# A two-layer graph network on one core: a running sum kept in PSUM, and three groups of rows gathered before they are projected

## The chip, the core and the metric

One core of a Trainium2 chip runs the whole program. The metric is the device time of one execution in microseconds (us). Lower is better. Engine names are those of the profile: PE is TensorE (matmuls), DVE is VectorE, ACT is ScalarE, POOL is GpSimd, SP is SyncE. A "q" behind a name (SPq, ACTq) is the queue of that engine when it issues a DMA.

## What is computed

Two layers over the same graph of N = 12500 nodes with 96 features and E = 400000 edges, sorted by destination. Cut to what matters:

```python
# layer 0, then x = layernorm(x + layer0(x))
message = concat([x[src], x[dst], edge_feat]) @ W_msg + b_msg
message = relu(message);  message = gamma * (message - mean) * rsqrt(var + eps) + beta   # mean, var over all edges
agg = segment_sum(message, dst)
out0 = agg + node_feat
# layer 1, then x = layernorm(x + layer1(x))
e = relu(concat([h[src], h[dst]]) @ Wm1 + bm1) @ Wm2 + bm2
m = segment_sum(e * drop_mask, dst)
out1 = relu(concat([h, m]) @ Wu1 + bu1) @ Wu2 + bu2
```

The mean and variance of layer 0's messages need, over all edges, the sum of the messages and the sum of their squares. The second is what the first half of the change moves.

## The kernel before

**Tiling.** Edges are cut into G = 125 groups of 3200. A group has STEPS = 5 steps of ST = 5 tiles of 128 edges, so a layer has 625 steps and 3125 tiles. Nodes are 100 tiles of 125 rows, handled in NCH = 20 chunks of 5.

**Projection first, gather after.** The product `x[src] @ W` is made once per node (round 0 of `project`: load a chunk `xs`, transpose it on PE into `xT`, multiply, copy to `u_st` on ACT, store into the DRAM table `source_rows`). Then POOL gathers projected rows by source index with one indirect DMA per tile of 128 edges (L629, into `grows`). POOL's loop starts only when the whole table is stored: it waits for `u_out` (L619). In each step it waits for `idx_in[j]`, the index tile that SP loads.

**SP's queue in layer 0.** For each step SP waits for the five gathers (`gathered[j]`), writes them to the DRAM tensor `gathered_queue` (`enqueue`, L415), and two steps later waits for that write and loads the next group's indices (`load_indices`, L406). In the first 20 groups SP also loads one chunk of `x_all` and writes zeros to two chunks of `sums`, behind each group.

**What runs beside the gathers of layer 0.** Round 1 of `project` (ACT loads `xs` and stores `dest_rows`), then a statistics pass over the edge attributes, then layer 0's own loop, which reads the queue back three steps ahead (`dequeue`, ACT) and so starts with a stock of gathered groups. In one step of that loop PE does five products and sums, DVE adds the product to the gathered rows (L1485, `pre<-ps,pre`), ACT takes relu (L1135) and squares (L1140), DVE adds the squares to `acc_sq` (L1474, function `add_squares`), and DVE makes the one-hot matrix of a later step (L1436, from the iota row kept in PSUM bank 1, `iota_ps`). `dequeue` of a slot waits for `msg_added`, the semaphore of `add_squares`. In the first 100 groups DVE also adds node features (L1448 to L1450).

**Between and after.** When layer 0 has ended come the coefficients, the normalisation of the nodes and round 2 of `project` with the table of layer 1. Then POOL gathers again and layer 1 reads `grows` directly. The last part updates the nodes.

`acc_sq` is a tile of 128 x 480 fp32 in SBUF, `pre` too. The line that matters:

```python
nc.vector.tensor_tensor(acc_sq[:, :], acc_sq[:, :], pre[:, j, :], ALU.add).then_inc(msg_added, 1)
```

Of the kernel before, what the change touches and what calls it, by code (L numbers as in the profile page):

```python
# [6 lines left out]
I32 = mybir.dt.int32  # L7
ALU = mybir.AluOpType
# [3 lines left out]
P = 128  # L12
# [4 lines left out]
def build_gnn(nc, x, src, dst, edge4, factors, W_node, b_node, g_node, beta_node, W_edge, b_edge, g_edge,  # L17
# [29 lines left out]

# [29 lines left out]
    with ctx:  # L77
# [54 lines left out]
        x_all = sb("x_all", [NP, NT * C])  # L132
        h_all = sb("h_all", [NP, NT * C])
        xs = [sb(f"xs{b}", [NP, CHC]) for b in range(2)]
        xT = [sb(f"xT{b}", [C1, CH * NP]) for b in range(2)]
        u_st = [sb(f"u_st{b}", [NP, CHC]) for b in range(2)]
# [11 lines left out]
        idx = sb("idx", [P, STEPS, ST], I32)  # L148
        grows = sb("grows", [P, STEPS, STC])
# [23 lines left out]
        iota_ps = ps[:, 1, 0:P]  # L173
        NW = TG // TR
# [10 lines left out]
        zero_w, zero_in, param_in, dst_in, xall_in = (sem(n) for n in ("zero_w", "zero_in", "param_in", "dst_in", "xall_in"))  # L185
# [20 lines left out]
        a_he, a_relu, a_bn, a_turn, a_mv = (sem(n) for n in ("a_he", "a_relu", "a_bn", "a_turn", "a_mv"))  # L206
        xn_scaled, xn_added, xn_done = (sem(n) for n in ("xn_scaled", "xn_added", "xn_done"))

        class EdgeSems:


            def __init__(self, k):
# [11 lines left out]
                self.turn = sem(f"turn{k}")  # L224
# [30 lines left out]
        norm_bnd, norm_turn, norm_agg, norm_eps, norm_root, norm_inv, norm_scaled, norm_done = (  # L255
            sem("norm_" + n) for n in ("bnd", "turn", "agg", "eps", "root", "inv", "scaled", "done"))
# [11 lines left out]
        N_PARAMS = len(PARAMS) - 1 + len(COLUMNS)  # L268
# [89 lines left out]

        def load_x(eng, c, b):
            eng.dma_start(xs[b][:, :], x_v[:, bass.ds(c * CHC, CHC)]).then_inc(xs_in[b], 16)  # L360
# [11 lines left out]
        def _(sp):  # L372
            for b in range(2):
                load_x(sp, b, b)
            sp.dma_start(*PARAMS[0]).then_inc(wa_in, 16)

            def store_u(k, c, i, b):

                sp.wait_ge(u_ready, NCH * k + c + 1)
                sp.dma_start(srows_v[k][:, bass.ds(c * CHC, CHC)], u_st[b][:, :]).then_inc(u_out[b], 16)  # L380
# [9 lines left out]
            for j in range(STEPS):  # L390
                sp.dma_start(idx[:, j, :], src_v[0:1, :, j * ST:(j + 1) * ST].rearrange("a p t -> (a p) t"))\
# [5 lines left out]
            sp.dma_start(proj_w[0][C:C1, 0:2 * C], zeros[0:1, 0:2 * C]).then_inc(zero_w, 16)  # L397
            sp.dma_start(proj_w[1][C:C1, 0:C], zeros[0:1, 0:C]).then_inc(zero_w, 16)
# [13 lines left out]
            def enqueue(i, j, more):  # L412

                sp.wait_ge(gathered[j], 16 * ST * (i + 1))
# [1282 lines left out]
```

## Time and profile before

| | us |
|---|---|
| median of 3 runs | 8495.26 (8476.35 to 8498.5) |
| the profiled execution, its time | 8513.02 |
| its span | 8511.3 |
| POOL busy in it | 6041.2 (71%) |
| PE busy in it | 7019.3 (82%) |
| first gather starts | 89.77 |
| last gather of layer 0 starts | 4141.77 |
| first gather of layer 1 starts | 4434.89 |

The profiled execution is 17.8 us above the median of the three runs. Busy shares are averages over stages with different limits. The chain that ended last is the place to begin, and then the stages one by one.

### The profile page before, as it was taken

How to read it: one execution, taken by the hardware profiler on the slowest of the kernel's cores; microseconds unless marked ns; L12 is line 12 of the kernel's file. 1: busy time of each engine (PE TensorE's matmuls, PEld its weight loads, DVE VectorE, ACT ScalarE, POOL GpSimd, SP SyncE). 2: the span in 40 equal slices, each digit the busy share in tenths (PEclk: the TensorE clock that was granted, in tenths of full speed). 3: DMA queues.
4: the chain of work that ended last, by engine and by line, in shares of the span. 5: the costliest groups of instructions: out<-in, count | busy, mean ns of one | idle time of the engine just before them, and what ended most of it. 6: DMA issues, size and time to landing. Idle time of an engine off the chain costs nothing.

```text
span 8511.3 us, 193724 instructions
## 1 busy us (share of the span) xinstructions
PE 7019.3 (82%) x67398; PEld 6687.1 (79%) x67398; DVE 3534.0 (42%) x7738; ACT 3331.1 (39%) x5408; POOL 6041.2 (71%) x6268
## 2 busy tenths in 40 slices
PE   6777799999987878777758888888888888888886
PEld 6566699999987777777658888888788888888886
DVE  2799966666653333333432222222222222222223
ACT  3677766666653443434332222222222222222223
POOL 4777777777777777777317777777777777777771
PEclk9999999999987777777659999999999999989997
DMA  4443355555544444444323333333333333333332
GB/s 138 126 111 101 87 145 149 149 148 150 149 135 122 121 120 119 120 120 121 94 83 82 84 83 83 83 83 83 83 83 83 83 83 83 83 82 84 83 83 84
DMA packets 801578, 890.42 MB, mean 105 GB/s; under 512 B 394030, under 2 KB 696542, under 8 KB 801542
## 3 DMA queue, kind: packets, MB, share of 16 engines
q1 hardware_dynamic: 433140, 388.34, 15.7%
q0 software_dynamic: 200000, 307.60, 15.2%
q10 hardware_dynamic: 168402, 194.03, 8.0%
q8 instruction: 20, 0.33, 0.0%
q14 instruction: 16, 0.13, 0.0%
HBM read 679.86 MB, written 209.45 MB: 104 GB/s over the span
## 4 chain that ended last, share of the span: by engine, by line
POOL 62%; issue 25%; DMA 9%; PE 1%; ACT 1%; SPq 1%; DVE 1%; POOLq 1%; ACTq 0%; DVEq 0%
POOL grows L629 62%; DMA grows<-source_rows,idx 3%; DMA idx<-in_src 2%; DMA dest_rows<-v_st 2%; DMA y_ch<-h_rows 1%; DMA gathered_queue<-grows 1%; DMA xs<-in_x 1%; SPq L415 0%; POOLq L620 0%; ACT xs L1196 0%; PE ps L667 0%; PE ps L651 0%; ACT u_st L1196 0%; DVE r L1315 0%; POOLq L627 0%
## 5 line engine op out<-in xcount | busy, mean ns | idle before, releaser
L629 POOL DMA_INDIRECT grows<-source_rows,idx x6250 | 6038.6, 966 | 2301.3 <-issue 1959.2
L765 PE MATMUL ps<-hm,onehot 128*128 128x97 f32 (+1 forms) x12500 | 1784.5, 294 | 319.4 <-ACT hm L1135 319.3
L765 PEld LDWEIGHTS ps<-hm,onehot 128*128 128x128 f32 x12500 | 1646.6, 208 | 344.4 <-ACT hm L1135 344.0
L875 PE MATMUL ps<-onehotT,win 128*96 128x128 bf16 x9375 | 1142.0, 236 | 663.7 <-DMA grows<-source_rows,idx 615.0
L875 PEld LDWEIGHTS ps<-onehotT,win 128*96 128x96 bf16 x9375 | 970.9, 136 | 734.4 <-issue 428.3
L1502 DVE TENSOR_TENSOR hm<-ps,pre 128x480 f32<-128x480 f32 x625 | 411.3, 658 | 2550.6 <-PE ps L885 2537.9
L877 PE MATMUL ps<-ident,grows 128*96 128x128 f32 x6250 | 1425.8, 314 | 0.0
L1095 ACT COPY onehotT<-ps 128x640 bf16<-128x640 bf16 x1252 | 859.2, 686 | 1290.9 <-PE ps L757 1262.4
L1436 DVE TENSOR_TENSOR onehot<-ps,rel 128x640 f32<-128x640 f32 x1254 | 1030.2, 822 | 312.9 <-PE ps L765 308.8
L1218 ACT ACTIVATE heT<-ps 96x640 f32<-96x640 f32 x625 | 437.5, 700 | 1806.6 <-PE ps L877 1790.0
L1065 ACT ACTIVATE heT<-ps,cols 96x640 f32<-96x640 f32 x1251 | 963.2, 790 | 189.0 <-DVE ea L1383 165.7
L1135 ACT ACTIVATE hm<-pre 128x480 f32<-128x480 f32 x625 | 377.3, 604 | 1419.6 <-issue 980.1
L783 PE MATMUL ps<-wc,heT 97*128 97x96 f32 x6250 | 912.9, 298 | 0.0
L877 PEld LDWEIGHTS ps<-ident,grows 128*96 128x96 f32 x6250 | 878.9, 184 | 0.0
L725 PE MATMUL ps<-eaT,we_blk 108*96 108x128 bf16 (+1 forms) x6255 | 784.6, 277 | 95.6 <-ACT heT L1065 94.3
L783 PEld LDWEIGHTS ps<-wc,heT 97*128 97x128 f32 x6250 | 834.2, 210 | 9.6
L885 PE MATMUL ps<-wm,heT 97*128 97x96 f32 x6250 | 833.9, 283 | 0.0
L885 PEld LDWEIGHTS ps<-wm,heT 97*128 97x128 f32 x6250 | 801.8, 203 | 0.0
L725 PEld LDWEIGHTS ps<-eaT,we_blk 108*96 108x96 bf16 (+1 forms) x6255 | 603.9, 163 | 205.7 <-ACT heT L1065 143.4
L1485 DVE TENSOR_TENSOR pre<-ps,pre 128x480 f32<-128x480 f32 x625 | 407.9, 653 | 685.5 <-PE ps L787 682.9
L757 PE MATMUL ps<-ident_b,onehot 128*128 128x128 bf16 x6260 | 596.1, 230 | 72.8 <-ACT eaT L1062 42.1
L1474 DVE TENSOR_TENSOR acc_sq<-acc_sq,pre 128x480 f32<-128x480 f32 x625 | 408.9, 654 | 534.3 <-ACT pre L1140 531.8
(163 smaller groups left out, 5671.0 us busy)
## 6 DMA issues: line engine op xcount, KB each, us to landing
gathered_queue<-grows SPq DMA_DIRECT2D x625, 240.0 KB
pre<-gathered_queue ACTq DMA_DIRECT2D x625, 240.0 KB
pre<-in_edge_attr SPq DMA_DIRECT2D x625, 240.0 KB
grows<-source_rows,idx POOLq DMA_INDIRECT x6250
idx<-in_src SPq DMA_DIRECT2D x1250, 2.5 KB
eas<-in_edge_attr ACTq DMA_DIRECT2D x251, 50.0 KB
source_rows<-u_st SPq DMA_DIRECT2D x40, 234.4 KB
win_ld<-dest_rows ACTq DMA_DIRECT2D x126, 72.0 KB
```

The costliest lines, as they stand in the source:

```text
L629: pool.indirect_dma_start(out=grows[:, j, t * C:(t + 1) * C], out_offset=None, in_=srows[k], in_offset=bass.IndirectOffsetOnAxis(ap=idx[:, ...
L725: last = nc.tensor.matmul(in_bank(bank, t), we_blk[0:rows_, r, :], eaT[0:rows_, b, q * P:(q + 1) * P], start=True, stop=True)
L757: last = nc.tensor.transpose(flat_b[:, at:at + P], high[:, t * P:(t + 1) * P], ident_b[:, :])
L765: last = nc.tensor.matmul(ps[:, 6, 0:WIDTH[k]], onehot[:, j, t * P:(t + 1) * P], hm[:, j, t, 0:WIDTH[k]], start=False, stop=(j == STEPS - ...
L783: nc.tensor.matmul(ps[:, 2 + j % 2, t * C:(t + 1) * C], heT[:, j, t * P:(t + 1) * P], wc1[:, :], start=(t == 0), stop=False)
L875: nc.tensor.matmul(o, win[:, m * C:(m + 1) * C], onehotT[:, j, t * P:(t + 1) * P], start=(m == 0), stop=False)
L877: last = nc.tensor.matmul(o, grows[:, j, t * C:(t + 1) * C], ident[:, :], start=False, stop=True)
L885: last = nc.tensor.matmul(ps[:, 7, t * C:(t + 1) * C], heT[:, j, t * P:(t + 1) * P], wm2[:, :], start=True, stop=True)
L1065: return nc.scalar.activation(heT[0:C, j, :], flat[0:C, bank * BANK:bank * BANK + ST * P], ACT.Relu, bias=cols[:, BE:BE + 1])
L1095: nc.scalar.copy(onehotT[:, j, :], flat_b[:, 2 * bank * BANK:2 * bank * BANK + ST * P]).then_inc(s.T_copied, 1)
L1218: nc.scalar.activation(heT[0:C, j, :], flat[0:C, at:at + ST * P], ACT.Relu).then_inc(s.H_relu, 1)
L1436: nc.vector.tensor_tensor(onehot[:, j, :].rearrange("p (t w) -> p t w", w=P), iota_ps.unsqueeze(1).to_broadcast([P, ST, P]), rel[:, bass.d ...
```

## The change

**The sum of squares.** `acc_sq` stays only as scratch space of the set-up. The running sum is now `sq_ps`, 4 x 96 columns of PSUM bank 1 beside the iota row. Since a bank has room for 384 columns there, a step's 480 columns are added in two instructions, the second onto the first 96 columns again, with a wait of DVE on its own semaphore between them; `msg_added` counts two per step.

**The first three groups.** SP first loads `idx_first`, the indices of groups 0 to 2. POOL gathers 75 tiles of raw rows of `x` into `x_all` (free at that time), before it waits for `u_out`. After round 0, PE and ACT treat them as 15 further chunks: transpose, copy, multiply by the same weights, copy back into `x_all`, and ACT writes them to `gathered_queue`. POOL's loop of layer 0 then starts at group 3. The `x_all` and zero chunks on SP's queue move from groups 0 to 19 to groups 8 to 27. Chunk slots in `xT` and `u_st` grow from 125 to 128 columns or rows. A few semaphores are merged (`turn`, `param_in`).

```diff
         iota_ps = ps[:, 1, 0:P]
+        SQ = ST - 1
+        sq_ps = ps[:, 1, P:P + SQ * C]
...
+            for j in range(STEPS):
+                sp.sem_inc(stored[j], 16 * EARLY)
+            sp.dma_start(idx_first[:, :, :], src_v[0:EARLY, :, :].rearrange("g p t -> p g t")).then_inc(wa_in, 16)
             for b in range(2):
                 load_x(sp, b, b)
             sp.dma_start(*PARAMS[0]).then_inc(wa_in, 16)
...
-            with sp.Fori(0, NCH) as i:
+            with sp.Fori(EARLY, FILL) as i:
                 queue_group(i)
-
-                sp.dma_start(x_all[:, bass.ds(i * CHC, CHC)], x_v[:, bass.ds(i * CHC, CHC)]).then_inc(xall_in, 16)
+            with sp.Fori(FILL, FILL + NCH) as i:
+                queue_group(i)
+
+                sp.wait_ge(first_out, 16 * NE)
+                c = i - FILL
+                sp.dma_start(x_all[0:NP, bass.ds(c * CHC, CHC)], x_v[:, bass.ds(c * CHC, CHC)]).then_inc(xall_in, 16)
...
+            pool.wait_ge(wa_in, 32)
+            for g in range(EARLY):
+                for j in range(STEPS):
+                    for t in range(ST):
+                        tile = g * TG + j * ST + t
+                        pool.indirect_dma_start(
+                            out=x_all[:, tile * C:(tile + 1) * C], out_offset=None, in_=x,
+                            in_offset=bass.IndirectOffsetOnAxis(ap=idx_first[:, g, j * ST + t:j * ST + t + 1], axis=0))\
+                          .then_inc(first_rows[g], 16)
             for k in range(2):
                 for b in range(2):
                     pool.wait_ge(u_out[b], 16 * (NCH // 2) * (k + 1))
-                with pool.Fori(0, G) as i:
+                LOADS = (1 - EARLY, G - EARLY + 1)[k]
+                with pool.Fori(EARLY * (1 - k), G) as i:
...
+            def transpose_first(e):
+                pe.wait_ge(first_rows[e // STEPS], 16 * TG)
+                pe.wait_ge(xT_ready, NCH + e)
...
+            def store_first(e):
+                act.wait_ge(proj_done, NCH + e + 1)
+                g, j = divmod(e, STEPS)
+                converted = x_all[:, e * STC:(e + 1) * STC]
+                nc.scalar.copy(converted, ps[:, 2 + 3 * (e % 2), 0:STC]).then_inc(u_ready, 1)
+                act.wait_ge(u_ready, NCH + e + 1)
+                act.dma_start(queue[g:g + 1, :, j * STC:(j + 1) * STC].rearrange("a p n -> (a p) n"), converted)\
+                   .then_inc(first_out, 16)
...
             def add_squares(n, j):
                 dve.wait_ge(msg_squared, n + 1)
-                after(dve, msg_added, n)
-                nc.vector.tensor_tensor(acc_sq[:, :], acc_sq[:, :], pre[:, j, :], ALU.add).then_inc(msg_added, 1)
+                after(dve, msg_added, 2 * n)
+                nc.vector.tensor_tensor(sq_ps, sq_ps, pre[:, j, 0:SQ * C], ALU.add).then_inc(msg_added, 1)
+                dve.wait_ge(msg_added, 2 * n + 1)
+                nc.vector.tensor_tensor(sq_ps[:, 0:C], sq_ps[:, 0:C], pre[:, j, SQ * C:], ALU.add).then_inc(msg_added, 1)
```

How the instructions stand on two engines. On POOL, from the last set-up instruction to the loop of layer 0, before (x25 is the body of the loop, one group):

```order
L599 MEMSET carry 128x128
L600 MEMSET carry_all 128x1
L620 UNCONDITIONAL_BRANCH
L620 ISA
L629 DMA grows<-source_rows,idx 128x96 x25
L620 REGISTER_ALU
L620 COMPARE_AND_BRANCH
```

and after the change:

```order
L615 MEMSET carry 128x128
L616 MEMSET carry_all 128x1
L638 DMA x_all<-in_x,idx_first 128x96 x75
L646 UNCONDITIONAL_BRANCH
L646 ISA
L655 DMA grows<-source_rows,idx 128x96 x25
L646 REGISTER_ALU
L646 COMPARE_AND_BRANCH
```

The 75 early gathers stand ahead of the loop and ahead of its wait for the table. On DVE, in layer 0's loop, steps 2 and 3 of a group, before:

```order
L1436 TENSOR_TENSOR onehot<-ps,rel 128x640
L1485 TENSOR_TENSOR pre<-ps,pre 128x480
L1474 TENSOR_TENSOR acc_sq<-acc_sq,pre 128x480
L1435 REGISTER_ALU
L1436 ISA
L1436 TENSOR_TENSOR onehot<-ps,rel 128x640
L1485 TENSOR_TENSOR pre<-ps,pre 128x480
L1474 TENSOR_TENSOR acc_sq<-acc_sq,pre 128x480
```

and after the change:

```order
L1551 TENSOR_TENSOR pre<-ps,pre 128x480
L285 REGISTER_ALU
L1538 TENSOR_TENSOR ps<-ps,pre 128x384
L1539 REGISTER_ALU
L1540 TENSOR_TENSOR ps<-ps,pre 128x96
L1499 REGISTER_ALU
L1500 ISA
L1500 TENSOR_TENSOR onehot<-ps,rel 128x640
L1551 TENSOR_TENSOR pre<-ps,pre 128x480
```

The order on DVE is the same; one addition with two SBUF inputs has become two with one SBUF and one PSUM input. On ACT, at the end of round 0, before:

```order
L991 COPY u_st<-ps 125x480 x2
L1046 CAST base_f<-base_i 1x125
L1047 CAST rel<-onehot 128x3125
L1049 CAST ident_b<-ident 128x128
L360 DMA xs<-in_x 125x480 x2
```

and after the change, the last two of the 15 new chunks and what follows them:

```order
L1074 COPY xT<-ps 96x640
L1080 COPY x_all<-ps 128x480
L1082 DMA gathered_queue<-x_all 128x480
L1080 COPY x_all<-ps 128x480
L1082 DMA gathered_queue<-x_all 128x480
L1110 CAST base_f<-base_i 1x125
L1111 CAST rel<-onehot 128x3125
L1113 CAST ident_b<-ident 128x128
L369 DMA xs<-in_x 125x480 x2
```

Round 1's first loads now stand behind the 15 chunks on ACT's queue.

## Rows read from the trace of the kernel before

**Rows 1.** The page: span, busy time by engine, chain that ended last.
```profile
span 8511.3 us, 193724 instructions
...
PE 7019.3 (82%) x67398; PEld 6687.1 (79%) x67398; DVE 3534.0 (42%) x7738; ACT 3331.1 (39%) x5408; POOL 6041.2 (71%) x6268
...
POOL 62%; issue 25%; DMA 9%; PE 1%; ACT 1%; SPq 1%; DVE 1%; POOLq 1%; ACTq 0%; DVEq 0%
```

**Rows 2.** Windows by stage: window, us, busy time (count) by engine, clock, DMA.
```profile
10.00:84.00 74.00, 63.99 (x293) 59.63 (x291) 0.00 (x0) 23.49 (x38) 0.00 (x0) 1.00 0.32 117
...
1090.00:2400.00 1310.00, 1299.90 (x16242) 1272.18 (x16242) 851.54 (x1786) 885.65 (x1512) 1006.72 (x995) 1.00 0.55 149
2600.00:4100.00 1500.00, 1186.32 (x10942) 1134.41 (x10941) 565.56 (x1135) 603.29 (x1023) 1145.59 (x1162) 0.75 0.44 120
...
4435.00:8342.00 3907.00, 3239.94 (x31416) 3168.91 (x31417) 983.14 (x1623) 869.32 (x1249) 2954.59 (x3124) 0.92 0.32 83
```

**Rows 3.** Timeline of POOL where layer 0's gathers end: start, us, instruction, [idle before].
```profile
4141.77 0.94 POOL L629 DMA_INDIRECT grows<-source_rows,idx  x1 [0.30 <-issue]
4434.89 0.95 POOL L629 DMA_INDIRECT grows<-source_rows,idx  x1 [292.18 <-DMA idx<-in_src]
```

**Rows 4.** Groups by line, POOL, 280:1080, 1087:4143.7 and 4430:8345: count, busy, mean ns, idle.
```profile
L629 POOL DMA_INDIRECT grows<-source_rows,idx x638 | 605.8, 950 | 194.6 <-issue 186.0 <-DMA idx<-in_src 8.5
...
L629 POOL DMA_INDIRECT grows<-source_rows,idx x2347 | 2340.8, 997 | 715.9 <-issue 695.8 <-DMA idx<-in_src 20.1
...
L629 POOL DMA_INDIRECT grows<-source_rows,idx x3125 | 2955.8, 946 | 1244.9 <-issue 950.3 <-DMA idx<-in_src 294.6
```

**Rows 5.** Timeline of all engines, 1500 to 1506 us, gathers and DVE alone.
```profile
1500.76 0.65 DVE L1474 TENSOR_TENSOR acc_sq<-acc_sq,pre 128x480 f32<-128x480 f32 x1
1500.88 1.34 POOL L629 DMA_INDIRECT grows<-source_rows,idx  x1 [0.30 <-issue]
...
1501.80 0.26 DVE L1449 TENSOR_TENSOR x_all<-x_all,h_all  x1 [0.22 <-DVE h_all L1448]
...
1502.29 0.83 DVE L1436 TENSOR_TENSOR onehot<-ps,rel 128x640 f32<-128x640 f32 x1
...
1502.53 0.94 POOL L629 DMA_INDIRECT grows<-source_rows,idx  x1 [0.30 <-issue]
...
1504.60 0.65 DVE L1474 TENSOR_TENSOR acc_sq<-acc_sq,pre 128x480 f32<-128x480 f32 x1
...
1505.03 1.03 POOL L629 DMA_INDIRECT grows<-source_rows,idx  x1 [0.30 <-issue]
```

**Rows 6.** Windows of tile acc_sq, DVE: us, busy (count of steps), clock, DMA.
```profile
1300.00:1700.00 400.00, 68.53 (x105) 1.00 0.55 149
...
3000.00:3400.00 400.00, 40.88 (x63) 0.76 0.44 120
```

**Rows 7.** One line, L1485: durations, first and last start.
```profile
L1485 DVE TENSOR_TENSOR pre<-ps,pre x625: 587/657/660, 1087.7 to 4156.3; 128x480 f32<-128x480 f32 x157
```

**Rows 8.** The chain that ended last, 60 to 92 us, its pieces in order.
```profile
64.55 6.24 DMA xs<-in_x
...
84.67 3.88 DMA source_rows<-u_st
...
89.77 1.13 POOL grows L629
```

**Rows 9.** Timeline, start of the kernel: the first transposes wait for the weights.
```profile
7.17 1.25 PE L651 MATMUL ps<-ident,xs 125*96 125x125 f32 x5 [7.17 <-DMA proj_w<-in_L_gnn_W_msg]
```

**Rows 10.** Timeline of round 0: transposes of a chunk, and of the next but one.
```profile
9.28 1.25 PE L651 MATMUL ps<-ident,xs 125*96 125x125 f32 x5 [0.86 <-ACT xT L988]
...
15.47 1.25 PE L651 MATMUL ps<-ident,xs 125*96 125x125 f32 x5
```

**Rows 11.** Groups by line, POOL, 100:300: idle time by what ended it.
```profile
L629 POOL DMA_INDIRECT grows<-source_rows,idx x144 | 139.8, 971 | 61.2 <-issue 42.4 <-DMA idx<-in_src 18.8
```

**Rows 12.** Timeline of ACT and its queue after round 0.
```profile
109.40 0.30 ACT L1046 CAST base_f<-base_i 1x125 f32<-1x125 int32 x1 [24.76 <-DMA onehot<-in_dst]
```

More of the change, by code:

```diff
@@ L46, in build_gnn @@
     NR = N + P
+    EARLY = 3
+    FILL = 8
+    NE = EARLY * STEPS
+    assert CH == ST and EARLY * TG <= NT
     PARTS = 3
@@ L129, in build_gnn @@
         DST, COUNT, FIRST, DUMP, OFF, TO = range(6)
-        x_all = sb("x_all", [NP, NT * C])
+        x_all = sb("x_all", [P, NT * C])
         h_all = sb("h_all", [NP, NT * C])
         xs = [sb(f"xs{b}", [NP, CHC]) for b in range(2)]
-        xT = [sb(f"xT{b}", [C1, CH * NP]) for b in range(2)]
-        u_st = [sb(f"u_st{b}", [NP, CHC]) for b in range(2)]
+        xT = [sb(f"xT{b}", [C1, CH * P]) for b in range(2)]
+        u_st = [sb(f"u_st{b}", [P, CHC]) for b in range(2)]
         v_st = [sb(f"v_st{b}", [NP, CH, PARTS, C], BF16) for b in range(2)]
@@ L679, in project, with project_first @@
                 project_chunk(r, *LAST)
-            project(0)
+            def transpose_first(e):
+                pe.wait_ge(first_rows[e // STEPS], 16 * TG)
+                pe.wait_ge(xT_ready, NCH + e)
+                for j in range(CH):
+                    tile = e * ST + j
+                    last = nc.tensor.transpose(in_bank(0, j, C, P), x_all[:, tile * C:(tile + 1) * C], ident[:, :])
+                last.then_inc(xs_T, 1)
+            def project_first(e):
+                pe.wait_ge(xT_ready, NCH + e + 1)
+                pe.wait_ge(u_ready, NCH + e - 1)
+                for j in range(CH):
+                    last = nc.tensor.matmul(ps[:, 2 + 3 * (e % 2), j * C:(j + 1) * C], xT[e % 2][0:C, j * P:(j + 1) * P],
+                                            proj_w[0][0:C, 0:C], start=True, stop=True)
+                last.then_inc(proj_done, 1)
+            project(0)
+            for e in range(NE):
+                transpose_first(e)
+                if e:
+                    project_first(e - 1)
+            project_first(NE - 1)
             pe.wait_ge(base_cast, 1)
-            pe.wait_ge(u_ready, NCH)
+            pe.wait_ge(u_ready, NCH + NE)
             nc.tensor.matmul(ps[:, 7, 0:G], ones[0:1, 0:P], base_f[:, :], start=True, stop=True).then_inc(base_bc, 1)
             pe.wait_ge(param_in, 16 * N_PARAMS)
-            pe.wait_ge(zero_w, 32)
             pe.wait_ge(repeat_ready, 1)
@@ L1044, in _ @@
                 if r == 0:
+                    for e in range(NE):
+                        copy_first_T(e)
+                        if e:
+                            store_first(e - 1)
+                    store_first(NE - 1)
                     act.wait_ge(dst_in, 32)
@@ L1519, in edges @@
                     dve.wait_ge(xT_ready, 3 * NCH)
+                else:
+                    nc.vector.memset(sq_ps, 0.0)
                 link(nc.vector.tensor_copy(iota_ps, iota_i[:, :]))
@@ L1592, in general_tile @@
                     own(nc.vector.tensor_tensor(u, message, message, ALU.mult))
-                    own(nc.vector.tensor_tensor(acc_sq[:, 0:C], acc_sq[:, 0:C], u, ALU.add))
+                    own(nc.vector.tensor_tensor(sq_ps[:, 0:C], sq_ps[:, 0:C], u, ALU.add))
                 dve.wait_ge(gen_t, by(T_STEPS, k, t, T_STEPS[k]))
@@ L1624, in message_sums @@
                      y_scaled, c + 1)
-                step(nc.vector.tensor_tensor(y_ch[b][:, :], y_ch[b][:, :], x_all[:, bass.ds(c * CHC, CHC)], ALU.add), y_added, c + 1)
+                step(nc.vector.tensor_tensor(y_ch[b][:, :], y_ch[b][:, :], x_all[0:NP, bass.ds(c * CHC, CHC)], ALU.add), y_added, c + 1)
                 for j in range(CH):
```

94 lines of the change are left out of this document (50 added, 44 removed).

## The prediction, made before the changed kernel was run

> **What bounds the kernel now.** I read the chain that ended last first, since busy shares mix stages: PE is busy for 82% of the span and POOL for 71%, yet 62% of the chain is POOL's gathers and 25% "issue" [rows 1]. In layer 1's stretch 3125 gathers take 2955.8 us of busy time and 950.3 us of idle time that nothing but "issue" ends (the 294.6 us beside it is the wait between the layers): (2955.8 + 950.3) / 3125 = 1.250 us per gather [rows 4]. POOL does one gather after another at its own pace. So the reader should see the kernel as four pieces on POOL: nothing until 89.77 us [rows 8], layer 0's gathers until 4141.77 + 0.94 = 4142.7, 292 us without any, layer 1's gathers [rows 3], and a tail.
>
> Is layer 0 bound by its gathers too? Its own loop starts at 1087.7 us [rows 7], with a stock. From 1090 to 2400 us PE is busy for 1299.9 of 1310 us at full clock [rows 2] and a step takes 400 / 105 = 3.81 us [rows 6]; a step's five gathers take 6.4. The loop catches up, and from 2600 us on it waits: PE is busy 1186 of 1500 us at a granted clock of 0.75 [rows 2], a step takes 400 / 63 = 6.35 us [rows 6], and the last step's addition starts at 4156.3 [rows 7], 14 us behind the last gather. The end of layer 0 follows its gathers.
>
> **What layer 0's gathers cost over their bare pace.** From 89.8 to 4142.7 us are 4052.9 us for 3125 gathers. At 1.250 us they would take 3906.2. The surplus of 146.7 us I split by the groups by line. From 280 to 1080 us, beside the statistics pass, a gather takes 950 ns, in layer 1 it takes 946, and beside layer 0's loop 997, over 2347 gathers [rows 4]: 2347 x 51 ns = 120 us. The timeline shows which gathers are long: one that starts 0.12 us behind the start of `acc_sq<-acc_sq,pre` takes 1.34 us, one that starts 0.43 us behind it takes 1.03; each is longer by about what was left of the addition. The gather at 1502.53 starts 0.24 us into L1436 and takes 0.94, the bare time [rows 5]. L1474 has two SBUF inputs, L1436 and L1485 read one from PSUM. A further 18.8 us in 100 to 300 us is idle time until an index tile landed, against 0.3 us of it for a normal gap, so some 17 us are stalls [rows 11]. The last 10 us are spread thin.
>
> The Trainium skill says the same of the ports ("SBUF — State Buffer", section "Who interferes with whom"): a VectorE instruction with two SBUF inputs holds the read interface that GpSimd needs, one with a single SBUF input does not; rows 5 agree with it. The same section infers that descriptor generation needs only the write interface, so that a `tensor_tensor` would not hold a gather up; the 1.34 us of rows 5 speak against that for a gather that reads its indices from SBUF, and by that sentence the first half of the change would give nothing (a rival below).
>
> **Part 1, the sum in PSUM.** It removes 625 of L1474. The two additions that replace it have the form of L1485, ps and pre in. If they leave POOL alone as L1485 does, the 120 us go. Bounds: 0 (they hold POOL as before) and 120; I take 120, since L1485 is the nearest row, same engine, operation and kinds of input. Their own price: 480 columns take about 0.65 us, 96 columns 0.26, a wait of DVE on itself 0.22 [rows 5], so by interpolation 384 columns take 0.55 and the pair 0.55 + 0.22 + 0.26 = 1.03 us, 0.38 more per step. On DVE the one-hot of two steps ahead is queued behind them, and ACT's `dequeue` waits for them, three steps ahead. DVE is busy 851.5 of 1310 us in the fast stage [rows 2], 65%; with 0.38 of 3.81 us more it is 75%. PE covers it there; later the waiting for gathers covers it. In the end it costs at most one step's 0.4 us.
>
> **Part 2, three groups early.** 75 gathers leave the loop: 75 x 1.250 = 93.8 us. They run ahead of the table instead. PE's first transpose, which waits for the same weights as POOL now does, starts at 7.17 us [rows 9]; the index load ahead of them in SP's queue adds a little. I take 7.5 us. Then the early gathers end at 7.5 + 93.8 = 101.3. The table was complete at 88.6 [rows 8], so the loop starts at 101.3 instead of 89.8, if round 0 is not held up by more than 12.7 us. Round 0 lives on its loads, 6.24 us for a pair [rows 8], and the DMA engines are 32% busy (the share is the number before the last in [rows 2]). Layer 1's stretch, gathers and all its other traffic together, has a share of 0.32 too [rows 2], so a stream of gathers adds less than that. I take half of it, 0.16 x 6.24 = 1 us per pair, 10 us in all, and the table is complete at about 98.6, still ahead of 101.3. The bound on the other side: each pair doubled, 10 x 6.2 = 62 us, table at 151, loop start at 151. Part 2 is then worth 93.8 - 11.5 = 82 us, and between 32 and 84.
>
> **What is moved, and its cover.** PE and ACT get 15 chunks. In round 0 chunks follow each other by (15.47 - 9.28) / 2 = 3.1 us when data are there [rows 10]: 15 x 3.1 = 46 us. Ten of them can follow round 0 from about 95 to 126 us, five need group 2's rows and end near 141. ACT stood idle for 24.76 us until 109.4 before [rows 12], so round 1 and all behind it move by some 32 us, and layer 0's loop starts near 1120. The cover is the stock: the loop may use (3931 - 1120) / 625 = 4.5 us per step before it, not POOL, ends layer 0 (3931 is worked out below); it needs 3.81, and with part 1's addition fully exposed 4.19. It catches up near 2850 us instead of near 2500. SP's 20 chunks of `x_all` and zeros move to groups 8 to 27, to 257 up to about 885 us; the loop needs them at 1120. They leave the stretch in which round 1 loads, so I take the index stalls at 8 instead of 17 us, between 0 and 17: 9 us gained. The longer PE and ACT queues of the set-up carry nothing else that ends late.
>
> **The sum.** 120 + 82 + 9 = 211 us. As a check by the other way: 101.3 + 3050 x 1.250 = 3913.8, plus 8 of stalls and 10 of rest is 3932 for the end of layer 0's gathers, 4142.7 - 3932 = 211. The stretch between the layers, layer 1 (all its DVE additions read PSUM already, and its gathers take 946 ns) and the tail move as they are. For the profiled execution 8513.0 - 211 = 8302; the median of the runs lies 17.8 us below the profile, so 8495.3 - 211 = 8284. If the spread of the runs comes from how often gathers meet L1474, the gain on the runs is smaller than in the profile; that is in the range.
>
> **Rivals.** (a) *The additions still hold POOL*, because it is the DVE instruction as such or its SBUF read that matters: only 91 us are gained, 8404. Against it, the gather of 0.94 us inside L1436 [rows 5] and 946 ns in a layer full of such instructions [rows 4]. (b) *The early gathers choke round 0*: the table comes at up to 151 us, up to 50 us lost, 8334. For it, round 0 is bound by DMA latency; against it, an engine share of 0.32. (c) *Slower: the loop becomes the bound.* If the DVE pair, its wait and the later start lengthen a step of layer 0 to 5.0 us, its last addition starts at 1120 + 3125 = 4245 instead of 4156.3, 89 us later: 8584. It decides from (4156 - 1120) / 625 = 4.86 us per step for slower than before. Against it: PE at 3.81 and DVE at 2.9 us of work per step. (d) *The two halves net to nothing*, the table and the additions both bad and the stalls doubled: about 8495.
>
> **Chances.** Forecast 0.80, (a) 0.07, (b) 0.08, (c) 0.03, (d) 0.02. The predicted time is 8284. The low end takes all stalls and rest away (18 us) and the spread of the runs (the lowest is 19 below the median): 8250. The high end takes in (b): 8335. (a) and (c) stay out, with (d) 0.12 in all. A measurement of this kernel can tell about 0.3% from no change. Faster by more than that: 0.95 (forecast, a, b); within 0.3%: 0.02; slower: 0.03.
>
> **What would show it.** In the changed kernel: the mean gather beside layer 0's loop at 946 to 950 ns; the 75 early gathers from about 7.5 to 101 us without gaps; the first gather from the table near 101 us and the last of layer 0 near 3932; round 1's first loads near 141 us; layer 0's loop from about 1120, the granted clock falling from 1.00 near 2850 us; 292 us between the layers as before. Wrong would be: gathers of 1.0 us and more beside `ps<-ps,pre`, a table that lands behind the early gathers, or PE busy without gaps up to the end of layer 0.

## The result, and the profile after

| | before | changed |
|---|---|---|
| median of the runs | 8496.5 us (4 runs, 8476.4 to 8498.5) | 8299.0 us (4 runs, 8295.6 to 8303.8) |
| profiled execution | 8513.0 us | 8299.3 us |
| first gather | 89.8 us | 10.1 us |
| first gather from the table | 89.8 us | 103.9 us |
| end of layer 0's gathers | 4142.7 us | 3935.3 us |
| first, end of layer 1's gathers | 4434.9, 8343.4 us | 4227.5, 8128.5 us |

The ratio is 0.9773 (95% interval 0.9756 to 0.979): 197.6 us less by the medians. The forecast was 8284, with a gain of 211; the time lies 15 us above it and inside the range of 8250 to 8335.

The page of the changed kernel answers to [rows 1]:

```profile
span 8297.5 us, 195868 instructions
...
PE 6897.9 (83%) x67623; PEld 6573.3 (79%) x67623; DVE 3658.6 (44%) x8363; ACT 3341.9 (40%) x5438; POOL 5917.7 (71%) x6268
...
POOL 65%; issue 26%; DMA 6%; ACT 1%; PE 1%; DVE 1%; POOLq 1%; SPq 0%; ACTq 0%; DVEq 0%
```

DVE is busy 125 us longer in a shorter span, and it costs nothing: POOL and its "issue" still make up 91% of the chain, DVE 1%. POOL is busy 124 us less for the same 6250 gathers.

The groups by line on POOL, in the order of 10 to 101, 280 to 1110, 1115 to 3936.5 and 4200 to 8135 us, answer to [rows 4]:

```profile
L638 POOL DMA_INDIRECT x_all<-in_x,idx_first x73 | 69.0, 946 | 28.6 <-issue 22.0 <-DMA proj_w<-in_L_gnn_W_msg 6.6
...
L655 POOL DMA_INDIRECT grows<-source_rows,idx x662 | 629.1, 950 | 201.8 <-issue 198.4 <-DMA idx<-in_src 3.4
...
L655 POOL DMA_INDIRECT grows<-source_rows,idx x2253 | 2134.2, 947 | 686.6 <-issue 674.8 <-DMA idx<-in_src 11.9
...
L655 POOL DMA_INDIRECT grows<-source_rows,idx x3125 | 2948.9, 944 | 1244.3 <-issue 949.4 <-DMA idx<-in_src 294.9
```

The third row is the one that matters: 947 ns beside layer 0's loop, where it was 997. The last is as telling in another way: in layer 1, which no edit touches, a gather takes 944 ns instead of 946. Why one gather does not suffer and another did is in the timeline, here of DVE and POOL near 1305 us (the counterpart of [rows 5]):

```profile
1304.87 0.56 DVE L1538 TENSOR_TENSOR ps<-ps,pre 128x384 f32<-128x384 f32 x1
...
1305.03 0.94 POOL L655 DMA_INDIRECT grows<-source_rows,idx  x1 [0.30 <-issue]
```

The gather starts 0.16 us into the PSUM addition, with 0.40 us of it left, and takes the bare 0.94. The same timeline at the places where the early gathers, the table's gathers and the 15 new chunks meet:

```profile
10.13 1.12 POOL L638 DMA_INDIRECT x_all<-in_x,idx_first  x1 [6.64 <-DMA proj_w<-in_L_gnn_W_msg]
...
101.42 0.94 POOL L638 DMA_INDIRECT x_all<-in_x,idx_first  x1 [0.30 <-DMA source_rows<-u_st]
102.67 0.94 POOL L638 DMA_INDIRECT x_all<-in_x,idx_first  x1 [0.30 <-issue]
103.92 0.94 POOL L655 DMA_INDIRECT grows<-source_rows,idx  x1 [0.30 <-issue]
...
143.94 0.56 ACT L1080 COPY x_all<-ps 128x480 f32<-128x480 f32 x1 [1.57 <-PE ps L719]
...
144.99 0.31 ACTq L369 DMA_DIRECT2D xs<-in_x  x1
```

POOL goes from the last early gather to the first from the table after a normal gap of 0.30 us. The windows by stage, to be read with [rows 2]:

```profile
10.00:84.00 74.00, 55.74 (x255) 51.42 (x253) 0.00 (x0) 21.21 (x34) 55.88 (x60) 1.00 0.47 141
...
1130.00:2400.00 1270.00, 1264.40 (x15828) 1237.64 (x15826) 898.18 (x2076) 858.75 (x1475) 961.28 (x1013) 1.00 0.58 153
...
2740.00:2760.00 20.00, 19.97 (x249) 19.55 (x248) 14.64 (x35) 14.06 (x25) 15.12 (x17) 1.00 0.58 151
2760.00:2780.00 20.00, 16.30 (x184) 15.71 (x183) 10.48 (x26) 10.25 (x19) 15.12 (x17) 0.90 0.50 132
```

PE runs without gaps until 2760 us, then it has caught up with the gathers, and the granted clock falls from 1.00. In round 0 the early gathers add 0.15 to the share of the DMA engines (0.32 before), and PE, which waits for the loads, is busy 55.7 instead of 64.0 us of 74.

### The profile page after: what moved, and what is told of

It reads as the page before. It is cut to its first block, busy times and chain, and to the rows that moved or that the text cites. A ratio compares the mean times of both kernels' runs of the same rounds, so it can differ in the third digit from the quotient of the medians.

```text
span 8297.5 us, 195868 instructions
## 1 busy us (share of the span) xinstructions
PE 6897.9 (83%) x67623; PEld 6573.3 (79%) x67623; DVE 3658.6 (44%) x8363; ACT 3341.9 (40%) x5438; POOL 5917.7 (71%) x6268
## 3 DMA queue, kind: packets, MB, share of 16 engines
q0 software_dynamic: 200000, 307.60, 17.8%
## 4 chain that ended last, share of the span: by engine, by line
POOL 65%; issue 26%; DMA 6%; ACT 1%; PE 1%; DVE 1%; POOLq 1%; SPq 0%; ACTq 0%; DVEq 0%
POOL grows L655 64%; DMA grows<-source_rows,idx 2%; DMA dest_rows<-v_st 2%; DMA idx<-in_src 2%; POOL x_all L638 1%; DMA y_ch<-h_rows 1%; POOLq L646 0%; ACT xs L1261 0%; SPq L427 0%; ACT u_st L1261 0%; PE ps L693 0%; PE ps L991 0%; DVE r L1379 0%; POOLq L653 0%; ACT v_st L1041 0%
## 5 line engine op out<-in xcount | busy, mean ns | idle before, releaser
L655 POOL DMA_INDIRECT grows<-source_rows,idx x6175 | 5844.2, 946 | 2180.7 <-issue 1861.9
L811 PE MATMUL ps<-hm,onehot 128*128 128x97 f32 (+1 forms) x12500 | 1723.8, 288 | 220.3 <-ACT hm L1200 220.0
L811 PEld LDWEIGHTS ps<-hm,onehot 128*128 128x128 f32 x12500 | 1590.5, 202 | 237.4 <-ACT hm L1200 236.9
L829 PE MATMUL ps<-wc,heT 97*128 97x96 f32 x6250 | 876.6, 290 | 0.0
L829 PEld LDWEIGHTS ps<-wc,heT 97*128 97x128 f32 x6250 | 799.5, 203 | 8.7
L803 PEld LDWEIGHTS ps<-ident_b,onehot 128*128 128x128 bf16 x6260 | 471.3, 106 | 90.4 <-issue 75.1
```

What stands on the lines that cost most here:

```text
L655: pool.indirect_dma_start(out=grows[:, j, t * C:(t + 1) * C], out_offset=None, in_=srows[k], in_offset=bass.IndirectOffsetOnAxis(ap=idx[:, ...
L803: last = nc.tensor.transpose(flat_b[:, at:at + P], high[:, t * P:(t + 1) * P], ident_b[:, :])
L811: last = nc.tensor.matmul(ps[:, 6, 0:WIDTH[k]], onehot[:, j, t * P:(t + 1) * P], hm[:, j, t, 0:WIDTH[k]], start=False, stop=(j == STEPS - ...
L829: nc.tensor.matmul(ps[:, 2 + j % 2, t * C:(t + 1) * C], heT[:, j, t * P:(t + 1) * P], wc1[:, :], start=(t == 0), stop=False)
```

## The experiments

All kernels below were measured beside the kernel before, on several chips; its median on them was 8491 to 8516, so ratios are the numbers to compare across sets. For single terms I use the profiles and a quantity that I call the **surplus**: the time from layer 0's first gather to the end of its last, less 3125 times the mean interval of layer 1's gathers in the same profile. For the changed kernel that is 3935.3 - 10.1 - 3125 x 1.2483 = 24 us, for the kernel before 4142.7 - 89.8 - 3125 x 1.2507 = 144 us.

**Same kernels again.** Neither is edited; this asks how far one profile stands for the others.

> The changed kernel itself, unaltered, beside the others of this set on one chip. In the first set its neighbour with an extra PSUM-fed addition took 8318, and the kernel before 8512 instead of 8496. If that is the chip, the changed kernel takes 8310 to 8318 here and before 8505 to 8515; if it is the extra addition, 8299 to 8303. Bare gathers of layer 1 were 944 ns in three profiles and 947 in three others: if that belongs to the program, this one shows 944 again.

> The kernel before, once more, for a second profile. The first had 144 us of layer 0 above bare gathers and 947 ns per bare gather. Theory (both vary from one execution to the next): the surplus lies in 110 to 150, and the time is 8513 plus its difference from 144 and minus 16 if the bare gather is 944 ns. Rival (both belong to the program): 144 and 947 again, 8511 to 8515.

```profile
L655 POOL DMA_INDIRECT grows<-source_rows,idx x3125 | 2955.9, 946 | 1245.1 <-issue 950.3 <-DMA idx<-in_src 294.8
```
```profile
L629 POOL DMA_INDIRECT grows<-source_rows,idx x3125 | 2948.9, 944 | 1244.1 <-issue 949.8 <-DMA idx<-in_src 294.3
```

These are layer 1's gathers in the second profile of the changed kernel and of the kernel before. The two have changed places: 946 now for the changed kernel (profiled time 8315.9; median 8315.9, ratio 0.9765 [0.9752, 0.9779]), 944 for the kernel before (8488.3). The interval differs by 2.5 ns, and 6250 gathers make 16 us of it; the changed kernel's two profiles differ by 16.6. So it differs between two executions of one kernel and is no effect of the edit. From here on I compare profiles of one pace. At 946 ns the change is worth 8513.0 - 8315.9 = 197.1 us, at 944 ns 8488.3 - 8299.3 = 189.0. The 213.7 us between the first two profiles hold some 16 us that are no effect of the change.

**The sum in PSUM alone**, in the kernel before (the lines that set up, clear and read the sum change with it and are left out):

```diff
-                after(dve, msg_added, n)
-                nc.vector.tensor_tensor(acc_sq[:, :], acc_sq[:, :], pre[:, j, :], ALU.add).then_inc(msg_added, 1)
+                after(dve, msg_added, 2 * n)
+                nc.vector.tensor_tensor(sq_ps, sq_ps, pre[:, j, 0:SQ * C], ALU.add).then_inc(msg_added, 1)
+                dve.wait_ge(msg_added, 2 * n + 1)
+                nc.vector.tensor_tensor(sq_ps[:, 0:C], sq_ps[:, 0:C], pre[:, j, SQ * C:], ALU.add).then_inc(msg_added, 1)
```

> The kernel before with the first half alone: the sum of squares in PSUM, no early gathers. Theory (an addition with two SBUF inputs holds up gathers that start under it, and nothing else of the sum matters): the mean gather beside layer 0's loop falls from 997 to 946-950 ns, the time lies 80 us (early start) and about 8 us (index stalls) above the changed kernel's 8299, so 8387. Rival 1 (any addition on DVE holds a gather up, the gain is all from the early start): mean gather near 997 ns or more, time near 8497. Rival 2 (the halves are not additive, each gives most of the gain): below 8350.

```profile
L631 POOL DMA_INDIRECT grows<-source_rows,idx x2345 | 2226.9, 950 | 715.4 <-issue 694.3 <-DMA idx<-in_src 21.0
```

Median 8401.8, ratio 0.9867 [0.9851, 0.9884]. Beside layer 0's loop (1090 to 4032 us) a gather takes 950 ns and the surplus is 32 us. At the pace of 946, which this profile had, it is 8513.0 - 8398.9 = 114.1 us faster than the kernel before. Part 1 is worth nearly what was forecast when it stands alone.

**The three early groups alone**: the changed kernel with the one addition in SBUF put back. It ran twice, in different sets. The lines left out are those of the experiment before, turned round.

```diff
-                after(dve, msg_added, 2 * n)
-                nc.vector.tensor_tensor(sq_ps, sq_ps, pre[:, j, 0:SQ * C], ALU.add).then_inc(msg_added, 1)
-                dve.wait_ge(msg_added, 2 * n + 1)
-                nc.vector.tensor_tensor(sq_ps[:, 0:C], sq_ps[:, 0:C], pre[:, j, SQ * C:], ALU.add).then_inc(msg_added, 1)
+                after(dve, msg_added, n)
+                nc.vector.tensor_tensor(acc_sq[:, :], acc_sq[:, :], pre[:, j, :], ALU.add).then_inc(msg_added, 1)
```

> The changed kernel with the sum of squares back in SBUF, one addition per step: the second half alone. Theory: gathers beside layer 0's loop take 985 to 1012 ns on average, the time is 8299 plus 105 to 120, so 8404 to 8419, and its runs scatter by some 20 us as those of before did (8476 to 8498), since how often a gather starts under an addition changes from run to run; the changed kernel's scatter by 8. Rival (the early start gives all): 8299 to 8310. Rival (scatter has another cause): the runs agree within 8 us.

> The kernel with early gathers and the sum back in SBUF, once more, for a second profile of the same program. Its first profile had 98 us of layer 0 above bare gathers (24 to 28 with the sum in PSUM) and was the fastest of four runs, 8371 against 8388 to 8396. Theory (how often a gather starts under an addition changes from one execution to the next): the surplus differs from 98 by 10 us or more, and the time moves with it. Rival (it belongs to the program, the scatter has another cause such as the bare gather's 944 or 947 ns): 96 to 100 us again.

```profile
L655 POOL DMA_INDIRECT grows<-source_rows,idx x2254 | 2207.0, 979 | 687.0 <-issue 666.6 <-DMA idx<-in_src 20.4
```
```profile
L655 POOL DMA_INDIRECT grows<-source_rows,idx x2250 | 2191.0, 974 | 685.9 <-issue 676.4 <-DMA idx<-in_src 9.4
```

The first set gave a median of 8391.0 (8371.0 to 8396.2, ratio 0.9856 [0.9839, 0.9872]), the single later run 8353.3. The rows are the gathers beside layer 0's loop in the two profiles: 979 and 974 ns, surplus 98 and 80 us. In the two profiles of the kernel before it was 144 and 136. Expected were 985 to 1012 ns and 105 to 120 us above the changed kernel. So the same addition costs POOL less in the kernel that starts early, and not the same each time: what it costs is how many gathers happen to start under one. Counted over the traces beside layer 0's loop, 371 and 356 gathers are held up under it in the two profiles of the kernel before, by 119 and 112 us in all, but 290 and 244 here, by 79 and 67 us. The difference lies in the stage in which PE runs without gaps. From 1120 to 2400 us, before and with the early groups:

```profile
L629 POOL DMA_INDIRECT grows<-source_rows,idx x972 | 984.6, 1013 | 296.4 <-issue 285.8 <-DMA idx<-in_src 10.7
```
```profile
L655 POOL DMA_INDIRECT grows<-source_rows,idx x1001 | 976.0, 975 | 305.1 <-issue 291.4 <-DMA idx<-in_src 13.7
```

The second profiles have 1001 and 965 ns there. From 2800 to 3900 us, where the loop waits for the gathers, all four have 984 to 987. Why the early groups change how the two engines fall against each other in the first of these stages is open.

Part 2 alone is worth 8488.3 - 8371.0 = 117 us (135 in the later run), more than the start alone gives, and part 1 on top of it only 8371.0 - 8299.3 = 72 (54), all at 944 ns. The two parts do not add up to the sum of their effects alone, 114 + 117 = 231; together they give 189 to 197.

**One more addition per step, three forms.** These separate what it is in `acc_sq<-acc_sq,pre` that holds a gather up. Each adds one instruction of 480 columns ahead of the pair in the changed kernel, and its result is not used (with the first and third, `acc_sq` is also cleared once more in the set-up, which is left out below): with two SBUF inputs, with one PSUM and one SBUF input, and a copy with one SBUF input.

```diff
 dve.wait_ge(msg_squared, n + 1)
 after(dve, msg_added, 2 * n)
+nc.vector.tensor_tensor(acc_sq[:, :], acc_sq[:, :], pre[:, j, :], ALU.add)
```

> The changed kernel with one more addition per step of layer 0, acc_sq <- acc_sq, pre, 480 columns, both inputs in SBUF; its result is used nowhere. Theory: 625 times about 0.18 us on the gathers, the mean gather beside the loop near 995 ns, 8299 + 110 = 8409 (100 to 125 more). Rival (the placement of the sum matters, not the ports): the extra work is hidden like any other on DVE, 8299 to 8305.

```diff
+nc.vector.tensor_tensor(acc_sq[:, :].rearrange("p (a b) -> p a b", b=C), iota_ps[:, 0:C].unsqueeze(1).to_broadcast([P, ST, C]),
+                        pre[:, j, :].rearrange("p (a b) -> p a b", b=C), ALU.add)
```

> The changed kernel with one more addition per step of layer 0 of the same size and length, acc_sq <- iota row of PSUM, pre, so with one SBUF input; its result is used nowhere. Theory: DVE goes from 71% to some 87% busy in the fast stretch, gathers stay at 946-950 ns, 8299 within 5 us. Rival (DVE's work as such holds gathers up or the loop becomes the bound): 20 to 120 us more.

```diff
+nc.vector.tensor_copy(acc_sq[:, :], pre[:, j, :])
```

> The changed kernel with one more copy per step of layer 0, acc_sq <- pre, 480 columns of fp32, SBUF to SBUF, one input; its result is used nowhere. Theory A (what holds gathers up is the second SBUF input, read through an interface they share): no collisions, within 5 us of the changed kernel. Theory B (such a copy runs at two elements per cycle through both port pairs, as the Trainium skill's page SBUF - State Buffer, section Who interferes with whom, states): gathers that start under it wait, up to its 0.3 us, some 20 to 50 us more.

| added per step | ratio | mean gather beside the loop | against the changed kernel at the same pace |
|---|---|---|---|
| two SBUF inputs | 0.9843 [0.9826, 0.9859] | 977 ns | 8369.6 - 8299.3 = +70 us |
| PSUM and SBUF | 0.9768 [0.9751, 0.9784] | 950 ns | 8318.0 - 8315.9 = +2 us |
| copy, one SBUF input | 0.9803 [0.9788, 0.9818] | 961 ns | 8337.5 - 8299.3 = +38 us |

One gather of each, from the timelines of the three kernels in this order; the first row of each pair is the added instruction:

```profile
1326.88 0.65 DVE L1539 TENSOR_TENSOR acc_sq<-acc_sq,pre 128x480 f32<-128x480 f32 x1
...
1327.03 1.32 POOL L655 DMA_INDIRECT grows<-source_rows,idx  x1 [0.30 <-issue]
```
```profile
1330.42 0.65 DVE L1539 TENSOR_TENSOR acc_sq<-ps,pre 128x480 f32<-128x480 f32 x1
...
1330.52 0.95 POOL L655 DMA_INDIRECT grows<-source_rows,idx  x1 [0.31 <-issue]
```
```profile
1355.26 0.40 DVE L1539 COPY acc_sq<-pre 128x480 f32<-128x480 f32 x1
...
1355.39 1.08 POOL L655 DMA_INDIRECT grows<-source_rows,idx  x1 [0.30 <-issue]
```

The first two instructions have one shape, one duration, one output tile and one place; only one input differs, and that decides between 1.32 and 0.95 us. That settles rival (a): neither the DVE instruction as such nor its SBUF input and output beside a PSUM input holds POOL. The added PSUM form even raises DVE's load to 1024 of 1270 us in the fast stage (898 without it) and moves the end by 2 us. The size of the first I had too high: +110 was expected, +70 came, again because fewer gathers met an addition than I had taken from the kernel before.

The 70 us are not all paid under the added instruction either. Counted over the trace, each gather put down to the DVE instruction under which it starts, gathers are held up for 52 us under the added one and for 20 us under L1448, an addition that was there before (`ea<-ea_r,ea`, both inputs in SBUF). In the changed kernel, where it is L1447, they lose 1.5 us under it. The added instruction moves it to where more gathers start.

The copy was open, and the theory that it holds gathers up too is the one that stands. Adding it costs 38 us, of which the count finds 19 under the copy itself and 16 more under L1448 (17.5 instead of 1.5). One such gather, in the kernel with the copy:

```profile
1140.74 0.47 DVE L1448 TENSOR_TENSOR ea<-ea_r,ea 128x300 bf16<-128x300 f32 x1
1140.87 1.16 POOL L655 DMA_INDIRECT grows<-source_rows,idx  x1 [0.30 <-issue]
```

The copy moves 480 columns in 0.40 us, where the additions take 0.65, and the gather that begins 0.13 us into it takes 1.08. The Trainium skill has a rule that fits ("SBUF — State Buffer", section "Who interferes with whom"): a copy or a cast from SBUF to SBUF can run in a mode that uses both of VectorE's port pairs, one of them shared with GpSimd, and then it contends although it has a single SBUF input. The 0.40 us and the 1.08 us agree. My prediction gave that section without this exception.

**A loop that is too slow**: the cover of the longer DVE queue taken away. A reduction over every column four times, unused, is added in the same place.

```diff
+nc.vector.reduce_sum(acc_sq[:, :], pre[:, j, :].unsqueeze(2).to_broadcast([P, STC, 4]), AX.X)
```

> The changed kernel with 2.05 us more DVE work per step of layer 0, a reduction over 1920 elements with one SBUF input; its result is used nowhere. It tests the cover. DVE's work per step goes from 2.7 to 4.7 us, above the 4.5 us per step that the stock of gathered rows allows. Theory: the loop starts at 1124, its 625 steps at 4.75 to 5.0 us end at 4093 to 4249 instead of 3951, so the time is 8299 + 140 to 300; the gathers end near 3935 as before. Rival (the queue has more slack than that, DVE's work stays hidden): within 20 us. Rival (gathers are held up by any DVE work): the mean gather rises above 960 ns.

Groups by line on DVE and the window of all engines, both 1300 to 1900 us, then L1553 (the former L1485) from first to last, then POOL's first gather of layer 1:

```profile
L1539 DVE TENSOR_REDUCE acc_sq<-pre 128x480 f32<-128x1920 f32 x123 | 263.8, 2144 | 3.7 <-ACT pre L1205 3.4
...
1300.00:1900.00 600.00, 516.21 (x5767) 490.92 (x5767) 570.69 (x879) 316.57 (x538) 454.28 (x479) 0.94 0.51 136
...
L1553 DVE TENSOR_TENSOR pre<-ps,pre x625: 589/648/660, 1121.0 to 4172.4; 128x480 f32<-128x480 f32 x157
...
4454.23 0.95 POOL L655 DMA_INDIRECT grows<-source_rows,idx  x1 [510.22 <-DMA idx<-in_src]
```

600 us hold 123 steps, 4.88 us each, with DVE busy 571 of them. Layer 0's gathers still end at 3944 us, but the loop ends at 4172, and POOL then idles 510 us instead of 292. The one run took 8523 us, 224 more than the changed kernel at the same pace (140 to 300 were expected) and 35 more than the kernel before at that pace. The gathers themselves are not held up, though the reduction reads and writes SBUF for 44% of the time (264 of 600 us); beside the loop, 1120 to 3944 us, a gather takes 950 ns:

```profile
L655 POOL DMA_INDIRECT grows<-source_rows,idx x2251 | 2138.3, 950 | 686.2 <-issue 662.1 <-DMA idx<-in_src 24.1
```

So what costs here is the loop alone. That is rival (c)'s mechanism, at the step of 4.86 us from which it was to decide. The changed kernel's own step is 400 / 106 = 3.77 us at full clock, 1.1 us of cover below it.

**How many early groups.** Two, then four. With four, the index load is split too, so that POOL begins on group 0's indices alone.

```diff
-    EARLY = 3
+    EARLY = 2
```

> The changed kernel with two early groups instead of three. It shows when the table of projected rows is complete while gathers run, which three groups hide (they end at 103.9). Theory (the gathers lengthen round 0 by 10 us, from a table at 88.6 to one near 101): 50 early gathers end near 72.7, POOL stands idle until about 99 to 102, the loop has 25 gathers more, so layer 0 ends 27 to 30 us later and the time is the changed kernel's plus 28. Rival (the table is complete at 90 as before): plus 17. Rival (round 0 is slowed only while gathers run, and they now stop at 73): the table near 96, plus 23.

```diff
-    EARLY = 3
+    EARLY = 4
...
-            sp.dma_start(idx_first[:, :, :], src_v[0:EARLY, :, :].rearrange("g p t -> p g t")).then_inc(wa_in, 16)
+            sp.dma_start(idx_first[:, 0, :], src_v[0:1, :, :].rearrange("a p t -> (a p) t")).then_inc(first_out, 16)
+            sp.dma_start(idx_first[:, 1:EARLY, :], src_v[1:EARLY, :, :].rearrange("g p t -> p g t")).then_inc(xall_in, 16)
...
-            pool.wait_ge(wa_in, 32)
+            pool.wait_ge(first_out, 16)
             for g in range(EARLY):
+                if g == 1:
+                    pool.wait_ge(xall_in, 16)
...
```

> A candidate to beat both: four groups early instead of three, and POOL waits only for the indices of the first group, not for the weights behind two loads of x. Theory: the first gather starts at 4 to 5 us instead of 10.1, the 100 early gathers end near 129, after the table is stored (101), so POOL has no gap and all of layer 0 comes 5 to 6 us earlier: the changed kernel minus 5. Rival (round 0 or the conversion of 20 chunks ends too late, or the loop of layer 0 starts too late): no gain or slower by up to 10 us.

The chain with two groups, from the table's last transfer on, and the first gather from the table; then, with four, the first early gather and the first from the table:

```profile
92.63 3.75 DMA source_rows<-u_st
...
97.42 0.94 POOL grows L655
```
```profile
97.42 0.94 POOL L655 DMA_INDIRECT grows<-source_rows,idx  x1 [25.61 <-issue]
```
```profile
3.93 1.13 POOL L641 DMA_INDIRECT x_all<-in_x,idx_first  x1 [0.43 <-POOL carry_all L617]
...
129.18 0.95 POOL L658 DMA_INDIRECT grows<-source_rows,idx  x1 [0.31 <-issue]
```

With two, POOL runs dry at 72 us and waits 25.6 us for the table, which lands at 92.63 + 3.75 = 96.4 us: with 50 gathers beside it, round 0 is 7.8 us longer than the 88.6 of before [rows 8]. It costs 8331.8 - 8299.3 = 32 us at equal pace (ratio 0.9803 [0.9787, 0.9819]). 25 fewer gathers done early are 31.2 us, less the 6.5 us by which the loop starts earlier: 24.7. Index stalls add 5.7 us and a longer pause between the layers 4. The table at 96 is what the second rival said, with 23 us; the two additions were in none of the three forecasts. With four there is no wait, and gathers start 6 us earlier, but the median is 8311.3 (ratio 0.9758 [0.9745, 0.9772]) against 8315.9 in the same set, where 5 us were expected. The intervals overlap; whether it beats the changed kernel is not settled. In the profile its layer 0 gathers ended 7.8 us earlier and layer 1's began only 3.0 us earlier, since the pause between the layers grew from 292 to 297 us.

**Where the chunks of `x_all` stand in SP's queue.** From group 3 on instead of 8, right behind the early groups, where round 1 loads:

```diff
-    FILL = 8
+    FILL = 3
...
-            with sp.Fori(EARLY, FILL) as i:
-                queue_group(i)
```

> The changed kernel with the 20 loads of x_all and the zeros back in the first groups of the loop (groups 3 to 22 instead of 8 to 27), beside round 1. Theory (the forecast's 9 us for index stalls): stalls of POOL on index tiles in 100 to 300 us go from 8.7 to 15-25 us, the time rises by 5 to 12 us; SP's wait for the stores of the early groups (until about 147 us) can add to it. Rival (the stalls come from round 1's own loads and stores): within 3 us.

POOL's gathers from 100 to 300 us, in the changed kernel and in this one:

```profile
L655 POOL DMA_INDIRECT grows<-source_rows,idx x148 | 144.5, 976 | 52.0 <-issue 43.3 <-DMA idx<-in_src 8.7
```
```profile
L653 POOL DMA_INDIRECT grows<-source_rows,idx x143 | 138.9, 972 | 57.7 <-issue 41.7 <-DMA idx<-in_src 15.9
```

The index stalls rise by 7.2 us and the profiled time by 6.0, to 8305.2, at the same pace. By the runs the ratio, 0.9775 [0.9758, 0.9791], can't be told from that of the changed kernel.

## Why the prediction came out 15 us low, step by step

**The bound: as predicted.** POOL does gather after gather at 1.250 us (1.2483 and 1.2508 in the two profiles of the changed kernel), the pause between the layers is 292.1 us, and layer 1 and the tail moved as they were. The slower loop of the experiment shows the other side of the claim: a loop below the pace costs nothing, one above it all.

**Part 1, forecast 120 us: right in its mechanism, some 6 us too large.** The pair of additions leaves POOL alone; the two extra additions that differ in one input show it. Alone it gave 114. The surplus of layer 0 did not fall to the forecast's 18 us but to 24 and 28. I had put all of the 51 ns by which a gather was longer than in layer 1 down to L1474, and the count bears that out: beside the loop, 118.6 of 120.9 us of excess fall to gathers that start under it in the profile of before. What I left out is that other instructions hold gathers up once L1474 is gone:

```profile
1321.21 0.31 DVE L1446 CAST ea<-ea_r 128x300 bf16<-128x300 f32 x1
...
1321.26 1.07 POOL L655 DMA_INDIRECT grows<-source_rows,idx  x1 [0.30 <-issue]
```

L1446 casts edge attributes from SBUF to SBUF; the gather that begins 0.05 us behind it takes 1.07 us. It is an instruction of the same kind as the added copy. It stands in both kernels, but 0.1 us fell under it before and 4.3 us now; L1447 and L1441, the instructions on the same tiles, have 1.5 and 1.4 us. All gathers beside the loop have an excess of 8.2 us. The rest of the surplus of 24 us is 9 us of excess ahead of the loop and 7 us of index stalls. No run takes these instructions away, so that part is counted and not tried.

**What DVE pays: right.** 384 columns take 557 ns (forecast 0.55), DVE is busy 898 of 1270 us in the fast stage, 71% (forecast 75%), and the step is 3.77 us, no longer than before.

**Part 2, forecast 82 us: close, 80.** The first gather came at 10.1 instead of 7.5 us, so the loop began at 103.9 instead of 101.3. I had costed the index load ahead of the weights as "a little", and it is 2.6 us. The 84 us at the top of my bound have no working: with the 11.5 us of later start, 82 was the most. Nothing else moved: the gathers ran without gaps, and it was they and not the table that set 103.9. The table's last transfer landed at 101.1 us in this profile (the row at 101.42 above names it) and at 99.3 in the second; forecast was 98.6. So round 0 was lengthened by 12.5 and 10.7 us, 2 of them because the weights, too, come 2.1 us later behind the index load (forecast 10). POOL needs about a microsecond between table and first gather (96.4 to 97.4 us with two groups), so the first gather at 103.9 had a margin of under 2 us, thinner than the 2.7 of the forecast: with one group less it is the table that ends the wait.

**The moved work: right.** Round 1's loads were issued at 145.0 us (forecast 141), layer 0's loop began at 1123.8 (1120), the index stalls were 7 us (8.7 of idle time less the normal gaps; forecast 8). The loop caught up at 2760 rather than 2850 us; a stock of gathered rows that ends 90 us earlier changes no sum, since the gathers decide from there on.

**The step that failed: carrying the profile over to the runs.** The forecast for the profiled execution, 8302, met 8299.3, and that near hit is partly luck: at the pace of the profile of before it is 8315.9, 14 us later, made up of 10 us of surplus, 2.5 of the start and 2.4 because I took 1.250 for 1.2508 over 3125 gathers, less 1.4 in what follows layer 0's gathers. The step from there to the medians, "the median of the runs lies 17.8 us below the profile", taken off again as if it were constant, was wrong. The offset belonged to one execution: between the two profiles of the kernel before lie 24.7 us, 16 of pace (944 against 946 ns) and 8 of gathers that met an addition (surplus 144 and 136). That most of its runs had the faster pace is inferred, since only a profiled execution shows it. In the changed kernel profile and median agree to 0.3 us. Without that step, the terms give 8302 as against 8299; with it 8284. The gain on the runs, 197.6 us by the medians of 4 runs each, equals the 197.1 of two profiles at 946 ns and lies 9 above the 189.0 at 944.

**The two parts are not independent**, and my sum took them so. With the early groups the SBUF addition costs 56 to 74 us (surplus 80 and 98, less 24) and not 112 to 116, by the count 67 and 79 against 112 and 119, so what I booked as part 1 is partly a gain of part 2 that nobody planned. The sum holds because it took part 1 as it is worth without the early groups and part 2 as the bare start; part 2 alone would have been forecast some 35 us too low.

## What to carry to other kernels

Where GpSimd issues indirect gathers back to back and sets the end, give VectorE's long additions beside them one input in PSUM: at the same duration on VectorE, one operand decided between 70 us and 2, and adding a plain SBUF copy of 0.40 us cost 38, half of it under the copy and most of the rest under an addition that it had moved. Bring gathers forward into a stretch where the queue is idle, in such a number that the last ends just behind the data that the next ones need: one group less cost 32 us, one more gave nothing that could be told from zero. And before an offset between one profile and a median is carried into a forecast, a second profile of the same kernel should say whether it stays.

## What was not expected of the hardware

- The bare gather has two paces, 944 and 946 ns (1.2483 and 1.2508 us from one to the next), fixed within a profiled execution and different between two of one program. On 6250 gathers that is 16 us of 8300. The two programs changed places between two sets; the cause is open.
- How much an addition with two SBUF inputs costs the gathers depends on how their starts fall. 625 of them cost 112 to 116 us in the kernel before, 56 to 74 in the one with the early groups, and 70 when added to the changed kernel. A gather that already runs when the addition begins is not held up (with two SBUF inputs added, the one at 1301.84 us is still running when the addition begins at 1302.43, and takes 0.94 us); one that starts under it ends up longer by what is left, less about 0.12 us (0.50 us left and +0.38; 0.27 left of the copy and +0.14). Counted over six traces, this holds within 0.015 us for all but 1 to 6 of the 184 to 392 gathers of each. One case is apart: of 135 gathers that start less than 0.04 us behind the beginning, 120 are not held up, and there the addition takes up to 0.73 us instead of 0.65. An added copy is often held up itself: 117 of the 625 take 0.45 to 0.65 us instead of 0.40, most of them begun 0.5 to 0.8 us into a gather.
- A single SBUF input is no guarantee: the fp32 copy from SBUF to SBUF holds gathers up (19 us directly, 38 in all, over 625 of 0.40 us), the much longer reduction from SBUF does not (950 ns per gather).
